# Swin block on one Trainium2 core: division, kept centre, last variance, value product and exponential of round 0 reordered

**Profiler page.** One profiled execution on the slowest core, in us unless ns is written; L12 is line 12 of the kernel. 1 busy time (PEld: TensorE's weight loads), 2 busy tenths in 40 slices (PEclk: granted clock), 3 DMA queues, 4 the chain that ended last, 5 costly groups with the idle time before them and its releaser, 6 DMA issues.

```text
span 172.8 us, 6347 instructions
## 1 busy us (share of the span) xinstructions
PE 154.2 (89%) x2688; PEld 86.3 (50%) x2688; DVE 121.2 (70%) x222; ACT 126.6 (73%) x177; POOL 91.3 (53%) x103
## 2 busy tenths in 40 slices
PE   7978699999999999999999999999999968876972
PEld 7535355664565557546645655575476533111210
DVE  4556995969796977879597969778796923351332
ACT  4444968668696889778786968897786369759990
POOL 7500659537585858485675858584857622002000
PEclk9999999999999999999999999999999999999999
DMA  3760000000000000000000000000000000013133
GB/s 76 210 227 0 4 2 4 4 0 4 2 8 0 4 0 4 6 6 0 4 4 0 4 4 2 4 4 4 0 6 0 4 0 4 0 61 121 64 121 121
DMA packets 3245, 4.71 MB, mean 27 GB/s; under 512 B 946, under 2 KB 1298, under 8 KB 3218
## 3 DMA queue, kind: packets, MB, share of 16 engines
q1 hardware_dynamic: 2840, 4.23, 7.1%
q0 software_dynamic: 256, 0.07, 0.4%
q10 hardware_dynamic: 122, 0.01, 0.1%
HBM read 2.21 MB, written 2.10 MB: 25 GB/s over the span
## 4 chain that ended last, share of the span: by engine, by line
PE 54%; ACT 26%; DVE 10%; issue 7%; ACTq 1%; DVEq 0%
PE ps L714 13%; ACT pt L264 11%; PE ps L624 9%; PE ps L698 7%; PE ps L732 6%; PE ps L739 5%; DVE s_sb L493 4%; ACT v_blk L317 4%; PE ps L630 3%; ACT hid L353 3%; PE ps L606 2%; PE ps L791 2%; ACT rstd L277 2%; ACT rstd L343 2%; PE ps L673 2%
## 5 line engine op out<-in xcount | busy, mean ns | idle before, releaser
L219 POOL TENSOR_TENSOR s_sb<-s_sb,mx 128x512 f32<-128x512 f32 x64 | 66.2, 1044 | 46.0 <-DVE mx L503 46.0
L493 DVE TENSOR_TENSOR s_sb<-ps,bias_t 128x512 f32<-128x512 f32 x64 | 43.7, 683 | 11.9 <-PE ps L698 11.9
L503 DVE TENSOR_REDUCE mx<-s_sb 128x8 f32<-128x512 f32 x64 | 43.9, 686 | 2.2
L264 ACT ACTIVATE pt<-ps 128x1024 f32<-128x1024 f32 x32 | 32.6, 1020 | 12.4 <-PE ps L714 12.3
L714 PEld LDWEIGHTS ps<-ident,s_sb 128*128 128x128 f32 x256 | 27.4, 140 | 22.5 <-issue 19.9
L714 PE MATMUL ps<-ident,s_sb 128*128 128x128 f32 x256 | 35.2, 279 | 2.1 <-ACT pt L264 1.4
L698 PE MATMUL ps<-k_m,q_sb 32*64 32x256 f32 x512 | 18.1, 386 | 2.4 <-DVE att L523 1.4
L732 PEld LDWEIGHTS ps<-pt,v_blk 128*32 128x32 f32 x1024 | 15.0, 110 | 9.8 <-ACT pt L264 9.3
L732 PE MATMUL ps<-pt,v_blk 128*32 128x64 f32 x1024 | 17.6, 220 | 1.5 <-ACT pt L264 0.6
L225 POOL TENSOR_TENSOR h_sb<-h_sb,rstd 128x512 f32<-128x512 f32 x8 | 10.2, 1278 | 16.1 <-ACT rstd L343 16.1
L353 ACT ACTIVATE hid<-ps,fb 128x1024 f32<-128x1024 f32 (+2 forms) x16 | 16.8, 1112 | 1.6 <-PE ps L777 1.5
(11 more groups left out here) (94 smaller groups left out, 179.5 us busy)
## 6 DMA issues: line engine op xcount, KB each, us to landing
x_sb<-in_x_dram SPq DMA_DIRECT2D x8, 256.0 KB, 4.9
out_dram<-y_sb SPq DMA_DIRECT2D x7, 256.0 KB, 2.0
out_dram<-y_sb SPq DMA_DIRECT2D x2, 128.0 KB, 1.8
raw_b<-in_L_conv_rpb_dram POOLq DMA_DIRECT2D x8, 8.0 KB, 2.8
f_nat<-in_L_conv_fc_w_dram SPq DMA_DIRECT2D x2, 16.0 KB
w_nat<-in_L_conv_qkv_w_dram ACTq DMA_DIRECT2D x1, 12.0 KB
p_nat<-in_L_conv_proj_w_dram SPq DMA_DIRECT2D x1, 4.0 KB
vec_r<-in_L_conv_ln_g_dram ACTq DMA_DIRECT2D x1, 0.1 KB
```

The costliest lines, as they stand in the source:

```text
L219: pool.tensor_tensor(tile, tile, mx[:, n % 4, :].unsqueeze(2).to_broadcast([128, 2 * NH, NT]), ALU.subtract).then_inc(shifted, 1)
L264: act.activation(pt[:, n % 8:n % 8 + 2, :, :, :].rearrange("p u a k n -> p (u a k n)"), ps[:, 4:6, :].rearrange("p u n -> p (u n)"), ACT.E ...
L493: dve.tensor_tensor(s_sb[:, n % NSB, :, :, :].rearrange("p a h m -> p a (h m)"), S_PS[g].rearrange("p (a k) -> p a k", a=2), bias_t[:, :, ...
L503: dve.reduce_max(mx[:, n % 4, :], s_sb[:, n % NSB, :, :, :].rearrange("p a h m -> p (a h) m"), AX.X)\
```

**Old kernel.**

| what | value |
|---|---|
| median of 3 runs | 175.2 us (173.99 to 179.06) |
| the profiled execution's own time | 174.56 us |
| its span, first to last instruction | 172.8 us |
| TensorE (PE) busy | 154.2 us, 89% |
| ScalarE (ACT) busy | 126.6 us, 73% |
| VectorE (DVE) busy | 121.2 us, 70% |
| GpSimd (POOL) busy | 91.3 us, 53% |
| chain that ended last | PE 54%, ACT 26%, DVE 10%, issue 7% |
| granted TensorE clock, whole span | 1.0 of full speed |

**Reference program.**

```
h = layernorm(xw) * g1 + b1                       # over the 32 channels
q, k, v = split(h @ qkv_w.T + qkv_b)              # 4 heads of 8
attn = softmax(q * 8**-0.5 @ k.T + bias)          # 64 x 64 for each window and head
xw = xw + (attn @ v) @ proj_w.T + proj_b
h = layernorm(xw) * g2 + b2
xw = xw + gelu(h @ fc1_w.T + fc1_b) @ fc2_w.T + fc2_b     # 32 -> 128 -> 32
```

**Patch.** Four edits. VectorE: `divide(c,0)` and `keep2(c-1)` come ahead of `find_max` of unit (1,3), whose add_bias stays where it was. ScalarE: the exponential of round 0 is two instructions of 512 columns, one for each bank, and each counts `expd` up by one. The value product of chunk 0 goes to bank 4, so `score(0,0)` waits for `log1` (the logarithm that reads bank 0) in place of `copy_v(0)`, and `turn(0,0)` waits for `copy_v(0)`. TensorE: `down(1)` comes behind `variance2(7)`.

```
@@ -261,8 +261,14 @@
                 act.wait_ge(turned, n + 2)
                 if n >= 8:
                     act.wait_ge(summed, n // 4 - 1)
-                act.activation(pt[:, n % 8:n % 8 + 2, :, :, :].rearrange("p u a k n -> p (u a k n)"),
-                               ps[:, 4:6, :].rearrange("p u n -> p (u n)"), ACT.Exp).then_inc(expd, 2)
+                if r == 0:
+
+                    for u in range(2):
+                        act.activation(pt[:, n % 8 + u, :, :, :].rearrange("p a k n -> p (a k n)"), T_PS[u], ACT.Exp)\
+                           .then_inc(expd, 1)
+                else:
+                    act.activation(pt[:, n % 8:n % 8 + 2, :, :, :].rearrange("p u a k n -> p (u a k n)"),
+                                   ps[:, 4:6, :].rearrange("p u n -> p (u n)"), ACT.Exp).then_inc(expd, 2)
 
             def square1(f):
                 act.wait_ge(centered1, f + 1)
@@ -313,7 +319,7 @@
 
                     dst = v_blk[r, f % 2, :, 16:48].rearrange("p w (k e) -> p w k e", e=16)
                     dst = dst[:, :, ::-1, HD * hh:HD * (hh + 1)]
-                    src = S_PS[1 if f else 0][r].rearrange("p (w k d) -> p w k d", k=2, d=HD)
+                    src = (S_PS[1] if f else T_PS[0])[r].rearrange("p (w k d) -> p w k d", k=2, d=HD)
                     ins = act.activation(dst, src, ACT.Copy)
                 ins.then_inc(v_copied, 1)
 
@@ -562,12 +568,14 @@
                 if there(p):
                     residual(p)
                 if there(c):
-                    for g in range(2, G):
-                        add_bias(c, 1, g)
-                        find_max(c, 1, g)
+                    add_bias(c, 1, 2)
+                    find_max(c, 1, 2)
+                    add_bias(c, 1, 3)
                     divide(c, 0)
                 if there(p):
                     keep2(p)
+                if there(c):
+                    find_max(c, 1, 3)
                 if p == NCH - 1:
                     square2_last()
                 if c == -1:
@@ -666,11 +674,9 @@
             def make_v(f):
                 if f >= 1:
                     pe.wait_ge(biased, unit_of(f, 0, 1) + 1)
-                else:
-                    pe.wait_ge(log1, 1)
                 for w in range(NW):
                     for hh in range(2):
-                        ins = pe.matmul(S_PS[1 if f else 0][NT * hh:NT * (hh + 1), NT * w:NT * (w + 1)], h1[:, f % 2, w, :],
+                        ins = pe.matmul((S_PS[1] if f else T_PS[0])[NT * hh:NT * (hh + 1), NT * w:NT * (w + 1)], h1[:, f % 2, w, :],
                                         wv[:, hh, :, :].rearrange("p k d -> p (k d)"), start=True, stop=True,
                                         tile_position=(0, NT * hh))
                 ins.then_inc(v_ready, 1)
@@ -683,7 +689,7 @@
                         pe.wait_ge(k_scaled, c)
                         pe.wait_ge(divided, 2 * (c - 1) + 1)
                     else:
-                        pe.wait_ge(v_copied, 1)
+                        pe.wait_ge(log1, 1)
                 else:
                     pe.wait_ge(v_copied, c + 1)
                     if there(c + 1):
@@ -708,6 +714,8 @@
                     pe.wait_ge(shifted, n + 1)
                     if n >= 2:
                         pe.wait_ge(expd, n - 1)
+                    else:
+                        pe.wait_ge(v_copied, 1)
                     for pr in range(2):
                         for hp in range(2):
                             i = 2 * pr + hp
@@ -857,10 +865,10 @@
                     center2(p)
                 if p == NCH - 1:
                     down(0, y_bank(0), slice(0, TC))
-                    down(1, y_bank(1), slice(0, TC))
                 if there(c):
                     turn(c, 2)
 
+            down(1, y_bank(1), slice(0, TC))
             for c in range(2, NCH - 1):
                 up(c + 1)
                 down(c, y_bank(c), slice(0, TC))
```

**After the run.** The edit saved 3.8% of the run time.

The changed kernel takes 167.72 us (median of 4 runs, 167.24 to 168.13). The kernel before, now with 4 runs, takes 174.66 us (173.99 to 179.06). The ratio is 0.962 with a 95% interval of 0.957 to 0.967, so the change is faster by 3.8%; the ratio leaves out the slow execution of 179.06 us. The profiled execution took 167.38 us with a span of 165.6 us, against 174.56 and 172.8 before: 7.2 us less span.

The account below looks back on a forecast made before the run. TensorE was taken as the bound, busy 15.24 of 15.85 us a period. The terms 0.56 + 3.3 + 0.6 + 1.3 = 5.8 us gave 168.8 from the profiled run, 169.4 from the median; forecast 169.0 us, range 167.0 to 172.0.

Parts of the forecast that it names:

- Value product in bank 4: Head, chunk 0: score(0,0) starts 0.56 us earlier, set by the masking of the keys; bounds 0 to 0.6.
- Round 0 in two pieces: Each period: turn(c,1) needs only the first piece for its first half, removing a 0.27 us stall; pair taken as 1.2 us.
- ties: Rival, each period: several releases arrive within 0.1 us of need, leaving 0.3 us a period; 170.3 us, chance 0.14.
- Division and kept centre: Each period: division and square come 0.60 us earlier, saving 0.29 us at score(c+1,0) and 0.10 at variance2.
- What is late next: Each period: at most 0.66 us lost, 0.55 taken for ties; six times 3.3 us (1.8 to 4.0).
- Last attention chunk: VectorE's chain to variance2(6): moves by one maximum, 0.6 us (0.3 to 0.6); the round 0 stall gives nothing here.
- variance2(7): Tail: put ahead of down(1), it starts 1.6 us earlier; up(4) then waits for the third add_y; 1.3 us (0.8 to 1.6).
- the late maximum: Rival, VectorE's queue: the moved maximum delays GpSimd and turn(c,3); at 2.0 us late, 178.7 us; chance 0.05.
- The split does not wait for its second piece: Rival denied here: turn(c,1) sees no release before the second piece ends, up to 0.37 us later; 172.6 us, chance 0.05.

Follow-up runs that it names:

- the order alone: The kernel before with only the division and the kept centre ahead of the last maximum on VectorE: 171.47 us, ratio 0.983.
- the run of the late maximum: The changed kernel with the last maximum moved behind the first add_bias of the next chunk: 176.01 us, ratio 1.008 to the kernel before.
- the first run: The kernel before with only the value product of chunk 0 in bank 4, a single execution: 175.36 us.

**Why the prediction was right.**

I forecast 169.0 us and a range of 167.0 to 172.0; it came out at 167.72. The direction and the mechanism of each part held. The sum was 5.8 us and the edits gave 6.7 in the profiled execution: every term was too small, and in the last chunk and in the period a wait was overlooked, as said below. Another 0.5 came from a head that happened to be earlier. That part of the profiled time is luck.

- *Value product in bank 4*, forecast 0.56, came as 0.72. The step that was off is the release, for which I took the 0.26 us of a division; behind the masking it took 0.10.
- *Round 0 in two pieces*, forecast 0.27 a period ahead of ties, is 0.27 (1.32 to 1.05). The single piece, which no row of the kernel before showed, takes 0.593 us on the mean, and the pair 1.08, below the 1.2 that I took. The rule of the Trainium skill (Advanced Engine Details and Errata, The Read-Write Bubble) holds in direction: two pieces cost 0.06 us more than one and four cost 0.18, on an engine with 1.04 us of cover. By the figures of the Trainium skill (VectorE: DVE Perf Modes, the TRN2 errata) a piece of 512 columns is 0.570 us, an estimate, and two are 1.14; neighbours overlap in the trace, so the sum of two is too much.
- *Division and kept centre*, forecast 0.29 and 0.10, are 0.30 and 0.10. The 0.10 could come in five of the six periods only, since the first has no variance2; the sum had counted it six times.
- *What is late next*: I took 0.11 us a period off for ties, and a full period gave 0.63 of the possible 0.66 (15.85 to 15.22 us; the six together 3.70, forecast 3.3). Nothing was lost at the score or at variance2, which follow at 1.02 and 1.05 us, the unstalled distances. About 0.05 was lost where I had not looked: attend(c,0) starts 2.28 us behind turn(c,1), and 2.23 before. Behind the division lies another error, its place. I let it start 0.60 us earlier, where the maximum had stood. But a maximum reads what the add_bias just before it writes and starts 0.72 us behind it (83.72 to 84.44); the division does not, and starts 0.59 us behind it (87.02 to 87.61). So the division moves by 0.73 us behind score(c,1) (from 7.12 to 6.39) and not by the maximum's own 0.60. With the 0.26 us of its release it is seen at 88.29, 0.2 us ahead of the score. At the 0.60 of my sum it would have been about level with it, so what these 0.13 us gave is not shown.
- *Last attention chunk*, forecast 0.6, is 0.72. The order alone gives 0.60, and the split the other 0.12. The prediction gave the split nothing here, since VectorE sets the time; but with the order alone VectorE itself waits there for the denominators of ScalarE, which the split brings 0.23 us sooner.
- *variance2(7)*, forecast 1.3, is 1.75 less 0.24, 1.5. variance2 started 0.06 us behind its square, where I had allowed 0.2; up(4) waited for the third add_y as I said, but for 0.97 us where the Gelu of chunk 3 was the next in line anyway, so it cost ScalarE only 0.40.
- *Rivals*: the run of the late maximum shows that mechanism and its price, and that the change keeps 0.7 us away from it (I had said 0.5). The split does not wait for its second piece: turn(c,1) starts 0.94 us behind the start of the first, before the pair of 1.08 has ended.

What I did not say is that the 0.27 of the split depends on the 0.29 of the division. My sum used both, which was right only because both edits were made.

**What to carry to other kernels.**

Removing a stall is worth nothing if the engine then only arrives earlier at a wait whose releaser has not moved. Ask for each part of a change what sets the time of the next releaser, and test the parts alone and together. A wait names only the releaser that came last: when it keeps its length and changes its name, two releasers arrive together and must be moved together. On an engine that takes its work in order, an instruction that reads what the one before has just written is a place to put independent work in between.

**What the runs showed of the hardware.**

TensorE's clock can fall for a few microseconds in the Gelu tail. In the second run of the value product alone, in whose kernel nothing near the tail was edited, these are the rows of up(4), down(3), up(5) and down(4):

```profile
157.87 1.14 PE L777 MATMUL ps<-h_sb,f_s 32*128 32x512 f32 x8 [1.43 <-ACT hid L353]
159.25 1.85 PE L791 MATMUL ps<-hid,f_st 128*32 128x512 f32 x8 [0.24 <-ACT hid L353]
...
161.03 2.00 PE L777 MATMUL ps<-h_sb,f_s 32*128 32x512 f32 x8
...
162.96 1.06 PE L791 MATMUL ps<-hid,f_st 128*32 128x512 f32 x8
```

A group of 1.07 us took 1.85 and one of 1.14 took 2.00. From 160 to 162 us the granted clock is 0.50, the lower of the engine's two levels, 1.2 GHz and not 2.4 GHz; from 163 us it is 1.00 again. Ahead of the fall TensorE had stood 1.43 us for a Gelu and 0.24 us for the next; it stands as long at both places in the trace of the kernel before, where the clock stayed. The windows of this run, the granted clock in the third column from the end:

```profile
154.00:160.00 6.00, 4.33 (x31) 0.97 (x32) 0.92 (x2) 5.52 (x7) 1.27 (x1) 0.95 0.24 90
160.00:166.00 6.00, 5.82 (x40) 1.15 (x32) 1.50 (x2) 4.10 (x5) 0.00 (x0) 0.77 0.16 62
```

The clock was granted at 0.77 of full speed on the mean from 160 to 166 us; in the trace of the kernel before both stretches have 1.00. It costs about 1.6 us (0.78 in down, 0.86 in up). A mean clock of 0.989 over the span, that of this trace, came in 3 of the 12 executions of this kernel and in 1 of the 17 of the kernel before, whose tail is the same. The single execution of the first run, on another chip, has it too, with the same groups slowed (1.79 and 2.06 us). What decides it was not tried.

VectorE starts the next instruction 0.60 us behind one of 0.69 us, and 0.72 us behind it if it must wait for its result (87.94 to 88.54, and 83.72 to 84.44, in the changed kernel). ScalarE's instructions overlap too: pieces of 0.593 us at a distance of 0.49.
